# A new order of work on four engines ahead of a mixture-of-experts pass, with a second-pass slot table copied by GpSimd

### What is the reference?

```python
def _swiglu(t, wa, wb, wo):
    h = silu(t @ wa.T) * (t @ wb.T)
    return h @ wo.T
t = layernorm(x).reshape(-1, 256)
scores = softmax(t @ gate_w.T)                 # (1024, 16)
weights, indices = top_k(scores, 2)
for e in range(16):                            # inner width 176
    w_e = sum(where(indices == e, weights, 0.0))
    y = y + _swiglu(t, w1[e], w3[e], w2[e]) * w_e[:, None]
z = _swiglu(t, sw1, sw3, sw2)                  # shared, inner width 352
out = x + y + z
```

### What does the change do?

TensorE runs `shared_up(4)` ahead of `prefix(3)`, `prefix(2)` ahead of `shared_down(0)`, and `prefix(1)` ahead of `attention(3)`. VectorE counts the slots of batch 1 ahead of attending batch 3, makes three low units fewer in the front, and does `add_z(2)` last; the plain steps 0 to 7 take two low units each, and step 14 takes none. ScalarE moves five high parts into steps 2 to 6. GpSimd places the rows of tile 1 and one of tile 2 ahead of `root(B + 3)`. The minimum of the two slot numbers, which VectorE wrote into the rows once all were placed, is now written to a table of its own, and GpSimd copies it into the rows.

```diff
@@ -39,9 +39,9 @@
 
 WIDE = DC * UP
 UPS = tuple(range(RAW, E)) + tuple(range(RAW))
-HI_UPS = tuple(range(E))
-LO_AT = {-1: 1, **{s: 2 - s % 2 for s in range(RAW)}, **{s: 1 for s in range(RAW, E - 1)}}
-LO_LATER = tuple((part, e) for e in range(RAW + 2, E) for part in ("up", "down")) + tuple(("up", e) for e in range(RAW))
+HI_UPS = (0, 1, 2, 3, *range(RAW, E), 4, 5, 6, 7)
+LO_AT = {-1: 1, **{s: 2 for s in range(RAW)}, **{s: 1 for s in range(RAW, E - 2)}}
+LO_LATER = (("down", RAW), *((part, e) for e in range(RAW + 1, E) for part in ("up", "down")), *(("up", e) for e in range(RAW)))
 LAST_BATCH = SHK * (B - 1)
 
 
@@ -148,6 +148,7 @@
         expert_t = tables[0:1, 512:512 + NSPILL * E].rearrange("p (j e) -> p j e", e=E)
         other = ints[:, 0:MAXT]
         spill_i = ints[:, 32:32 + TOPK * (NT - 1)]
+        first_of = ints[:, 48:48 + NT - 1]
         dest_of = ints[:, 64:64 + MAXT]
         slot_id = ints[:, 96:96 + MAXT]
 
@@ -350,16 +351,22 @@
             pool.wait_ge(blanked, 16)
             pool.wait_ge(slots_made, 1)
             place(0, 0)
+            root(B + 2)
             place(0, 1)
-            root(B + 2)
             place(1, 0)
+            place(1, 1)
+            pool.wait_ge(slots_made, 2)
+            place(2, 0)
             root(B + 3)
-            place(1, 1)
-            for b in range(1, B):
+            place(2, 1)
+            place(3, 0)
+            place(3, 1)
+            for b in range(2, B):
                 place_batch(b)
             pool.wait_ge(spill_made, 1)
             for b in range(B):
                 pool.wait_ge(x_placed[b], 16 * 2 * TOPK)
+            link(g.tensor_copy(pos[:, 1:NT, 0], first_of))
             for q in range(TOPK * (NT - 1) - 4):
                 spill(q)
             for j in range(MAXT):
@@ -441,35 +448,33 @@
             keep_xT(2)
             keep_xT(3)
             down_hi(0, 1)
+            shared_silu(1)
             normalise(B + 2)
-            shared_silu(1)
             shared_silu(2)
             keep_xT(4)
             keep_xT(5)
             down_hi(2)
+            shared_silu(3)
             normalise(B + 3)
             down_hi(3)
-            shared_silu(3)
             keep_xT(6)
             keep_xT(7)
             down_hi(4, 5)
-            up_hi(0, 1)
+            up_hi(0)
+            shared_silu(4)
             act.wait_ge(chosen_made, B)
             a.activation(logits, logits_ps, ACT.Copy).then_inc(logits_kept, 1)
             down_hi(6, 7)
-            up_hi(2, 3)
-            shared_silu(4)
-            up_hi(4, 5, 6)
             shared_silu(5)
-            up_hi(7, 8, 9)
+            up_hi(1, 2, 3)
             shared_silu(6)
+            up_hi(8, 9)
             down_hi(8, 9, 10)
+            shared_silu(7)
             up_hi(10)
-            shared_silu(7)
             down_hi(11)
-            up_hi(11)
             shared_silu(8)
-            up_hi(12, 13, 14, 15)
+            up_hi(11, 12, 13, 14)
 
             def step(s):
                 if exists(s + 2):
@@ -481,6 +486,8 @@
                     a.activation(to, xT_ps[n % 2][:, 0:D], ACT.Copy).then_inc(xT_hi_made, 1)
                 if s in (-2, -1, 0, 1):
                     down_hi(s + 14)
+                if s in (2, 3, 4, 5, 6):
+                    up_hi((15, 4, 5, 6, 7)[s - 2])
                 if exists(s + 1):
                     act.wait_ge(up_done, s + 2)
                     if s >= 1:
@@ -654,13 +661,8 @@
                                      placed[:, rest, :].unsqueeze(2).broadcast_to([P, NT - 1, TOPK, E]),
                                      picked[:, rest, :, :], ALU.mult))
                 link(v.tensor_reduce(spill_i.rearrange("p (i k) -> p i k", k=TOPK), pair_t[:, rest, :, :], AX.X, ALU.add))
-
-            def spill_ready():
-                for b in range(B):
-                    dve.wait_ge(x_placed[b], 16 * 2 * TOPK)
-                rest = slice(1, NT)
-                v.tensor_tensor(pos[:, rest, 0], pos[:, rest, 0], spill_i.rearrange("p (i k) -> p i k", k=TOPK)[:, :, 0],
-                                ALU.min).then_inc(spill_made, 1)
+                v.tensor_tensor(first_of, pos[:, rest, 0], spill_i.rearrange("p (i k) -> p i k", k=TOPK)[:, :, 0], ALU.min) \
+                    .then_inc(spill_made, 1)
 
             def tile_experts():
                 link(v.tensor_tensor(expert_t, spill_end[0:1, :].unsqueeze(1).broadcast_to([1, NSPILL, E]),
@@ -720,46 +722,42 @@
             attended_moments(1)
             choose(0)
             round_x(2)
+            round_ctx(3)
             slots(0)
-            round_ctx(3)
+            shared_mul(0)
             attend(2)
             attended_moments(2)
-            shared_mul(0)
+            choose(1)
             round_x(3)
-            choose(1)
             shared_mul(1)
+            slots(1)
             attend(3)
             attended_moments(3)
             shared_mul(2)
-            slots(1)
             choose(2)
             slots(2)
             shared_mul(3)
-            down_lo(0)
+            down_lo(0, 1)
             add_z(0)
+            down_lo(2)
             choose(3)
-            down_lo(1)
+            down_lo(3)
             slots(3)
-            down_lo(2, 3, 4)
             shared_mul(4)
-            down_lo(5)
+            down_lo(4)
             shared_mul(5)
-            down_lo(6)
+            down_lo(5, 6)
             overflow_tiles()
             spill_slots()
+            shared_mul(6)
             add_z(1)
-            spill_ready()
             down_lo(7)
-            shared_mul(6)
+            link(v.memset(hbuf, 0.0))
+            shared_mul(7)
             up_lo(8)
-            shared_mul(7)
-            down_lo(8)
             shared_mul(8)
-            link(v.memset(hbuf, 0.0))
-            up_lo(9)
+            tile_experts()
             add_z(2)
-            down_lo(9)
-            tile_experts()
             later = iter(LO_LATER)
 
             def step(s):
@@ -929,21 +927,21 @@
             gate_logits(3)
             shared_up(1)
             shared_up(2)
+            prefix(1)
             attention(3)
             turn_t(4)
             turn_t(5)
-            prefix(1)
             gate_logits(4)
             gate_logits(5)
             shared_up(3)
+            prefix(2)
             shared_down(0)
             turn_t(6)
             turn_t(7)
-            prefix(2)
             gate_logits(6)
             gate_logits(7)
+            shared_up(4)
             prefix(3)
-            shared_up(4)
             shared_up(5)
             count_all()
             shared_up(6)
```

### Where does the old version spend its time?

How to read it: one execution, slowest core, us unless ns; L and a number is a source line. 1 busy time by engine, 2 the same in 40 slices (tenths; PEclk the granted TensorE clock), 3 DMA queues, 4 the chain that set the end, 5 groups by cost and what they waited for, 6 DMA issues and landing times.

```text
span 154.8 us, 2762 instructions
## 1 busy us (share of the span) xinstructions
PE 119.8 (77%) x737; PEld 101.0 (65%) x737; DVE 111.9 (72%) x319; ACT 95.0 (61%) x261; POOL 86.1 (56%) x119
## 2 busy tenths in 40 slices
PE   0266024996995899889999999988999999887710
PEld 0124012874884678666687899978999999875500
DVE  1977899869956949967898899994656555413694
ACT  3343972961758769787875667774667776665000
POOL 6799604208367776287757778885455555561000
PEclk9999999999998579999999999999999999999996
DMA  5899999999999992452134347443433210002963
GB/s 176 271 386 387 319 331 320 254 404 397 403 395 397 403 349 84 132 62 56 48 91 128 103 135 168 137 114 105 121 91 76 79 48 5 0 0 67 373 244 132
DMA packets 21359, 30.14 MB, mean 195 GB/s; under 512 B 7288, under 2 KB 15676, under 8 KB 21216
## 3 DMA queue, kind: packets, MB, share of 16 engines
q1 hardware_dynamic: 17328, 24.68, 47.3%
q0 software_dynamic: 4016, 5.29, 12.5%
HBM read 20.43 MB, written 13.33 MB: 218 GB/s over the span
## 4 chain that ended last, share of the span: by engine, by line
PE 52%; DVE 23%; issue 7%; POOL 6%; DMA 5%; ACT 4%; DVEq 0%; POOLq 0%; SPq 0%; ACTq 0%
PE bank L1001 14%; PE bank L872 8%; PE bank L990 4%; PE bank L1014 4%; PE bank L979 4%; DVE x L689 4%; PE bank L885 4%; DVE r L560 2%; DMA lo_raw<-y_pairs 2%; PE bank L1032 2%; PE bank L1028 2%; PE bank L1031 2%; PE bank L1029 2%; PE bank L1030 2%; PE bank L857 2%
## 5 line engine op out<-in xcount | busy, mean ns | idle before, releaser
L326 POOL DMA_INDIRECT y_pairs<-mx,ints x31 | 35.0, 1128 | 21.7 <-ACT mx L503 12.5
L872 PE MATMUL bank<-r,sw 128*128 128x256 f32 (+1 forms) x96 | 26.8, 433 | 2.7 <-DVE h_plain L604 2.7
L1001 PE MATMUL bank<-w_hi,xT 128*128 (+1 forms) x92 | 24.0, 342 | 1.1 <-DVE w_lo L590 1.1
L872 PEld LDWEIGHTS bank<-r,sw 128*128 128x128 f32 (+1 forms) x96 | 19.3, 209 | 7.7 <-DVE h_plain L604 3.9
L308 POOL DMA_INDIRECT x_slots<-r x16 | 16.3, 1020 | 9.7 <-issue 5.0
L488 ACT ACTIVATE q_ctx<-bank 128x176 f32<-128x176 f32 x31 | 9.8, 317 | 15.3 <-PE bank L1001 12.4
L320 POOL DMA_INDIRECT x_slots<-r,ints x14 | 14.7, 1047 | 7.0 <-issue 3.7
L779 DVE TENSOR_TENSOR q_ctx<-q_ctx,bank 128x176 f32<-128x176 f32 x31 | 10.4, 337 | 10.4 <-ACT q_ctx L488 9.7
L392 ACT ACTIVATE r<-x,small 128x256 f32<-128x256 f32 x16 | 8.7, 593 | 14.3 <-POOL small L300 14.3
L1001 PEld LDWEIGHTS bank<-w_hi,xT 128*128 128x128 f32 x92 | 14.9, 189 | 1.5 <-issue 1.3
L1001 PE MATMUL bank<-w_lo,xT 128*128 (+1 forms) x46 | 14.8, 322 | 0.0
(11 more groups left out here) (139 smaller groups left out, 306.6 us busy)
## 6 DMA issues: line engine op xcount, KB each, us to landing
lo_raw<-weights_dram SPq DMA_DIRECT2D x16, 480.0 KB, 11.9
x_slots<-lo_raw SPq DMA_DIRECT2D x1, 4144.0 KB, 23.3
xg<-x_slots SPq DMA_DIRECT2D x31, 128.0 KB
hi_raw<-weights_dram SPq DMA_DIRECT2D x16, 128.0 KB, 12.1
lo_raw<-y_pairs SPq DMA_DIRECT2D x4, 512.0 KB, 5.0
sw<-shared_dram SPq DMA_DIRECT2D x1, 1088.0 KB, 8.7
x<-x_dram SPq DMA_DIRECT2D x4, 256.0 KB, 2.9
r<-context_dram SPq DMA_DIRECT2D x2, 512.0 KB, 6.6
```

The lines of the kernel that those rows point to most:

```text
L326: pool.indirect_dma_start(y_dram, bass.IndirectOffsetOnAxis(ap=dest_of[:, j:j + 1], axis=0), yo[:, j % YSLOT, :], None, bounds_check=TOPK ...
L872: last = mm(up_ps[n % 2][0:m, part * S:(part + 1) * S], sw[:, w0:w0 + m], xT_all[:, b, c, :], start=(c == 0), stop=(c == DC - 1))
L1001: last = mm(to, half[:, n % 2, c * P:(c + 1) * P], wt[:, bass.ds(e * row + c * UP, UP)], start=(q == 0), stop=(q == 3 * DC - 1))
```

### How long did it take before?

| what | value |
|---|---|
| time, median of 3 (range) | 157.44 us (157.23 to 157.49) |
| profiled execution: its time / its span | 156.51 us / 154.8 us |
| busy TensorE / VectorE / ScalarE / GpSimd | 119.8 / 111.9 / 95.0 / 86.1 us |
| shared up-products, twelve blocks of 8 matmuls | 26.8 us busy |
| sixteen first-pass placements on GpSimd | 16.3 us busy |
| chain that ended last: TensorE / VectorE / GpSimd | 52% / 23% / 6% |

### What was predicted before the run?

The prediction took the front to be bound by TensorE's written order and GpSimd's placements. Its terms, 2.7 + 1.1 - 0.2 = 3.6 us gained, gave 153.8 us, with a range of 151.6 to 156.2.

### Faster or slower?

Faster: a run takes 1.7% less time than it did.

| | kernel before | changed kernel |
|---|---|---|
| median of 20 runs (range), us | 157.27 (156.90 to 158.01) | 155.94 (153.46 to 157.35) |
| ratio of undisturbed runs, 95% interval | | 0.9832 (0.9802 to 0.9862) |
| profiled execution: time / span, us | 156.51 / 154.8 | 155.59 / 153.9 |

The changed kernel is faster: by the medians 1.33 us (155.94 / 157.27 = 0.9915). The ratio in the table is lower than that because it takes only the runs within 1.5% of the fastest, and the changed kernel's runs spread with TensorE's granted clock: 3 of 20 at 0.987 to 0.989 took 153.46 to 154.31 us, 14 at 0.974 to 0.980 took 155.18 to 156.34, 3 at 0.968 to 0.969 took 157.17 to 157.35.

What follows compares the result with a forecast made beforehand.

Steps and rivals of the forecast that it cites:

- the front: The stretch before the tiles start: 2.7 us gained in all, capped by the limit of the last placement.
- The idle time ahead of prefix(3): TensorE's 2.58 us standstill in the front: shared_up(4) fills most, about 2 us, plus 1 us of clock behind it.
- The placements: GpSimd, front: two placements of 1.27 us fill its wait for the last root, so the limit moves about 2.5 us.
- The step to tile 16: Step 15's up-product, 3.11 us after the one before behind the last low unit: moving it a step earlier gains 1.1 us.
- The plain steps: Four more low units on VectorE and five high parts on ScalarE in the plain steps: 0.2 us lost.
- The strongest way to be slower: VectorE can't take the four added units: eight plain steps last 0.4 us longer each, 158.2 us; chance of slower 0.08.

### Why the prediction held, and where its sum did not

The forecast was 153.8 us within 151.6 to 156.2, faster. The change made the kernel faster, 155.94 us against 157.27 by the medians of 20 runs, so the direction held, and the range did, by 0.26 us at its upper end; the forecast gain of 3.6 us was well over the 1.33 us of the medians.

**The main cause.** The front's new order starts the up-product of tile 0 earlier, at 69.02 us instead of 70.45 in the two traces: 1.43 us. The new places of the low units (the low parts of the split weights, which VectorE makes), put into the kernel before by themselves, bring nothing: 157.34 us against 157.01 for the kernel before on the same chip. In that run they give 1.36 us at tile 16 and take 1.39 us between tiles 0 and 10; in the changed kernel they give 1.36 and take 1.45. So the net gain is that of the front. The prediction's terms were 2.7 for the front, 1.1 for tile 16 and 0.2 lost; the traces show 1.43, 1.36 and 1.45 lost.

**The idle time ahead of prefix(3) (about 2 us, and 1 us of clock).** The prediction put `shared_up(4)` into the idle time. This mechanism was right, and on TensorE it gave more than the 3 us forecast: TensorE stood still 2.58 us there before and does not any more, the granted clock from 51.6 to 64 us rose from 0.81 to 1.00, and TensorE comes to the transpose of tile 0 at 61.41 us instead of 66.45, 5.04 us earlier. But only a part of this counts. In the kernel before the rows of tile 0 were there before TensorE, which did not wait; in the changed kernel it waits 2.83 us for them, until 64.24 us. So 2.21 of the 5.04 us move the start of the tiles, and the rest is a wait. With the one block put back behind prefix(3), 1.05 us of the idle time returned, the wait for the rows shrank to 0.31 us and ended at 64.44 us, and the kernel took 155.36 us, no longer than with the change.

**The placements (2.5 us).** This is the term that was wrong in the front. The prediction named the right limit, that tile 0 can't be loaded before the last placement, and the chain of the changed kernel runs through it: the last placement is issued at 59.68 us and lands 2.35 us later, then tile 0 is loaded in 2.08 us. But the prediction took the two placements that moved ahead of the last root (GpSimd's part of the normalisation of a batch) as 2 x 1.27 us gained. The rows of GpSimd show why it was 0.67 us, from 60.35 to 59.68. First the kernel before (start us, us, engine, line, operation, idle before):

```profile
34.96 1.17 POOL L308 DMA_INDIRECT x_slots<-r  x1 [4.64 <-DVE r L635]
...
39.52 1.07 POOL L308 DMA_INDIRECT x_slots<-r  x1 [0.52 <-issue]
42.88 0.21 POOL L298 TENSOR_SCALAR small<-small 128x2 f32<-128x2 f32 x1 [2.29 <-DVE small L533]
...
44.58 1.07 POOL L308 DMA_INDIRECT x_slots<-r  x1 [0.53 <-issue]
```

and the changed kernel:

```profile
35.71 1.17 POOL L309 DMA_INDIRECT x_slots<-r  x1 [5.19 <-DVE r L642]
...
43.35 0.97 POOL L309 DMA_INDIRECT x_slots<-r  x1 [0.30 <-issue]
44.34 0.26 POOL L299 TENSOR_SCALAR small<-small 128x2 f32<-128x2 f32 x1
...
46.09 1.27 POOL L309 DMA_INDIRECT x_slots<-r  x1 [0.53 <-issue]
```

Only 2.29 us of idle time were there to fill. The first placement starts 0.75 us later, because the rounding of the last context batch now comes ahead of the first slots on VectorE, and the last root is pushed back. Behind it the placements go on at 46.09 instead of 44.58, 1.51 us later, with eleven left instead of thirteen, which take 14.56 us instead of 16.74. So 2.18 - 1.51 = 0.67 us.

**What the early arrival turned into.** TensorE waits 2.83 us for tile 0's rows, and behind that wait the shared down-product takes 4.44 us, where it took 2.86 before: from 66 to 68 us the granted clock is 0.50, that is 1.2 GHz instead of 2.4. The prediction had no term for this. From the end of the wait to tile 0's up-product it takes 4.78 us (64.24 to 69.02), where the kernel before took 4.00 from the same transpose (66.45 to 70.45). So of the 2.21 us gained at the transpose 0.78 is lost again, and 1.43 is left. In the run with three low units put back into the front the clock stayed up behind a wait of 2.85 us, and the same work took 3.09 us (64.30 to 67.39). With the one product put ahead of the wait it ran at the full clock in 2.86 us, tile 0 started at 66.69 us and the kernel took 153.10 us, 2.84 us below the change's median. That this is near the 153.8 us forecast is chance: the front gave 3.76 us there instead of 2.7, and the stretch to tile 10 lost 1.61 instead of 0.2. The Trainium skill, in "TensorE: Matmul & The Clock Gate" (Part 1: The HAM clock gate), says that the clock is at its low level after idle time, and that the monitor behind it runs free of the kernel, so that the point at which the clock changes varies from run to run. The traces here agree that it varies: the clock fell behind a wait of 2.83 us and did not behind one of 2.85 us in another run. They differ on the idle time that it takes, which was shorter here than the section gives, and there the measurement decides.

**The step to tile 16 (1.1 us).** Right: the last low unit now comes a step earlier and tile 16 no longer waits for it, 1.36 us, from 3.35 to 1.99 between the first matmuls of tiles 15 and 16. The prediction read 3.11, because the piece of the chain for tile 15 begins 0.24 us after its first matmul. With the last low unit put back into step 14 the gap was 3.35 us again and the kernel took 156.54 us.

**The plain steps (0.2 us lost).** These are the steps of tiles 0 to 7, whose up-products take the plain float32 weights; the tiles behind them take split weights. The term was wrong by far: from tile 0 to tile 10 the up-products take 22.58 us instead of 21.13, 1.45 us more. The prediction read the room for four more low units off one window, from 76.3 to 87.4 us, in which VectorE was busy 9.79 of 11.10 us. That average mixes steps of one and two units and ends where the split tiles begin, whose rows VectorE has to subtract as well. The product rows of VectorE (L777, one a step) and the split rows (L768) in the changed kernel's timeline:

```profile
77.91 0.33 DVE L777 TENSOR_TENSOR q_ctx<-q_ctx,bank 128x176 f32<-128x176 f32 x1
...
79.99 0.34 DVE L777 TENSOR_TENSOR q_ctx<-q_ctx,bank 128x176 f32<-128x176 f32 x1
...
84.15 0.34 DVE L777 TENSOR_TENSOR q_ctx<-q_ctx,bank 128x176 f32<-128x176 f32 x1
...
86.23 0.42 DVE L768 TENSOR_TENSOR xT<-bank,xT 128x256 fp32r<-128x256 f32 x1
86.57 0.33 DVE L777 TENSOR_TENSOR q_ctx<-q_ctx,bank 128x176 f32<-128x176 f32 x1
...
88.61 0.42 DVE L768 TENSOR_TENSOR xT<-bank,xT 128x256 fp32r<-128x256 f32 x1
88.95 0.33 DVE L777 TENSOR_TENSOR q_ctx<-q_ctx,bank 128x176 f32<-128x176 f32 x1
...
91.46 0.33 DVE L777 TENSOR_TENSOR q_ctx<-q_ctx,bank 128x176 f32<-128x176 f32 x1
```

With two units a plain step of VectorE lasts 2.08 us, which fits into TensorE's 2.21. With the subtraction it lasts 2.38 to 2.51 us, and TensorE follows: from tile 7 to tile 10 it takes 7.38 us instead of 6.33. That is 1.05 of the 1.45 us.

The other 0.40 us is what a second cause leaves. Tile 4 follows tile 3 by 2.96 us, where it was 2.21, because ScalarE stands idle 1.01 us and TensorE behind it 0.55 (timeline of the changed kernel):

```profile
74.00 0.42 DVE L603 TENSOR_TENSOR w_lo<-lo_raw,w_hi 128x256 fp32r<-128x256 f32 x1
74.33 0.42 DVE L604 TENSOR_TENSOR w_hi<-hi_raw,stack_hi 128x256 fp32r<-128x256 f32 x1
...
74.79 0.51 ACT L392 ACTIVATE stack_hi<-hi_raw,small 128x256 fp32r<-128x256 f32 x1 [1.01 <-DVE w_hi L604]
```

ScalarE makes the high part of expert 15 in a ring of six buffers (`STACK_TMP`), so it has to wait for the low unit of expert 9, `down_lo(9)`. The kernel before made that unit in the front; the change makes it in step 0, as the second of two. The six kernels that leave it there have 2.94 to 2.96 us from tile 3 to tile 4, and the one that puts it back into the front, with two other units, 2.22. Tiles 1 to 3, which come 0.49 us sooner, hide a part of this. The prediction counted how busy VectorE is and not what waits for a unit that moves.

Moving ScalarE's five high parts out of the plain steps changed nothing (22.51 us from tile 0 to tile 10). Putting three low units back into the front, where VectorE stands idle 5.29 us ahead of tile 0, brought the stretch to 20.92 us. There a further limit came up at tiles 11 and 12, the scatters of GpSimd, which ScalarE waited for 2.3 us, so that tile 16 came 35.08 us after tile 0 instead of 34.56. What freer plain steps alone are worth in the end is therefore not shown.

**The strongest way to be slower.** This was that VectorE can't take the added units. It had the right engine, VectorE, and the wrong size: the eight plain steps were to lose 3.2 us, and the stretch lost 1.45, most of it where the plain steps end.

**What stays open.** The runs of the change fall into three groups by the granted clock, from 153.46 to 157.35 us. That the half clock behind the wait for tile 0 makes most of the step between the first two groups is argued from its cost, 4.78 - 3.09 = 1.69 us; no trace of one of the fastest runs of the changed kernel was taken. Which of the front's moves brings how much is not shown either: of all of them only the place of `shared_up(4)` was tested by itself. The table that GpSimd now copies let its first spill start at 63.29 us instead of 64.37; no run shows what that is worth.

### What carries over to other kernels?

When idle time on one engine is to be filled, first find what the next shared start waits for: here TensorE came 5.04 us earlier to a gate whose last placement GpSimd issued 0.67 us earlier, and the work that could run before the gate stood behind it. Before units are moved into a step, count the step's list on that engine, for each kind of step, against the pace of the engine that leads; a window's busy share hides the step that is over the pace. Then look for what waits for the moved unit: here another engine needed its buffer. A faster stage is then checked against the next ring of buffers, here GpSimd's scatters.

### What did the runs show of the hardware?

A short wait can cost TensorE its clock, and not each time. Behind 2.58 us of idle time sixteen shared matmuls took 5.98 us in the kernel before, and 5.18 in the run of the low units alone; behind 1.05 us 5.02; without idle time 3.62. Behind waits of 2.83 and 2.85 us twelve others took 4.44 us in one run and 2.76 in another. In the run with three low units more in the front, one of GpSimd's spill instructions took 2.11 us instead of 0.97, from 64.61 us, while VectorE made those units; why was not tried.
